# A decoder kernel whose feed-forward routing runs one body later and whose recurrence uses three ScalarE parts a unit

**Profile.** How to read it: one execution, slowest core, us unless ns; L and a number is a source line. 1 busy time by engine, 2 the same in 40 slices (tenths; PEclk the granted TensorE clock), 3 DMA queues, 4 the chain that set the end, 5 groups by cost and what they waited for, 6 DMA issues and landing times. The chain is left out here.

```text
span 2367.5 us, 45696 instructions
## 1 busy us (share of the span) xinstructions
PE 1848.2 (78%) x15381; PEld 1368.2 (58%) x15381; DVE 1283.8 (54%) x4209; ACT 1008.0 (43%) x1768; POOL 632.1 (27%) x708
## 2 busy tenths in 40 slices
PE   6999997899999698677732999999576388872930
PEld 3777675577777577455432999999443244430620
DVE  4666665566666697456552333333388554541138
ACT  2555453465555244443420222222387455551213
POOL 0000000000000011166552333333222125665632
PEclk9999998999999798877766999999777689985975
DMA  3111110111110220111103666666311034211235
GB/s 131 42 29 38 31 31 26 51 45 49 44 33 17 70 75 21 41 51 50 39 32 112 193 189 191 190 194 189 102 54 36 25 105 99 87 43 32 69 92 155
DMA packets 157280, 183.54 MB, mean 78 GB/s; under 512 B 59897, under 2 KB 90213, under 8 KB 156922
## 3 DMA queue, kind: packets, MB, share of 16 engines
q1 hardware_dynamic: 140028, 157.87, 22.8%
q0 software_dynamic: 14848, 20.19, 2.7%
q10 hardware_dynamic: 2304, 4.20, 0.5%
HBM read 112.70 MB, written 37.98 MB: 64 GB/s over the span
## 5 line engine op out<-in xcount | busy, mean ns | idle before, releaser
L1983 POOL DMA_INDIRECT first_out<-gated_y,gated_xs x144 | 139.8, 971 | 281.6 <-DVE gated_y L2087 257.5
L2076 DVE TENSOR_TENSOR gated_hT<-psum,gated_gate 128x512 f32<-128x512 f32 x144 | 99.7, 692 | 207.0 <-PE psum L2019 207.0
L1614 POOL DMA_INDIRECT first_in<-first_rows,first_index x128 | 129.1, 1009 | 104.6 <-DVE first_index L1600 64.4
L1614 POOL DMA_INDIRECT second_in<-second_ticket,second_index x128 | 125.3, 979 | 106.1 <-DVE second_index L1600 65.9
L2019 PE MATMUL psum<-gated_xT,gated_wg 128*128 128x256 f32 x576 | 149.0, 381 | 2.0 <-DMA gated_wu<-in_e_wu 2.0
L2019 PE MATMUL psum<-gated_xT,gated_wu 128*128 128x256 f32 x576 | 148.6, 381 | 0.0
L2031 PEld LDWEIGHTS psum<-gated_wd,gated_hT 128*128 128x128 f32 x1152 | 139.9, 192 | 4.9 <-DVE gated_hT L2076 1.3
L2031 PE MATMUL psum<-gated_wd,gated_hT 128*128 128x128 f32 x1152 | 140.3, 275 | 0.9 <-DVE gated_hT L2076 0.9
L2061 ACT ACTIVATE gated_gate<-psum 128x512 f32<-128x512 f32 x144 | 86.0, 597 | 124.4 <-PE psum L2019 124.4
L259 POOL TENSOR_TENSOR rotary_norm_rstd<-rotary_norm_var,half 128x4 f32<-128x4 f32 x16 | 16.2, 1010 | 386.2 <-DVE rotary_norm_var L214 386.2
L2019 PEld LDWEIGHTS psum<-gated_xT,gated_wu 128*128 128x128 f32 x576 | 110.0, 191 | 15.2
(11 more groups left out here) (420 smaller groups left out, 4576.6 us busy)
## 6 DMA issues: line engine op xcount, KB each, us to landing
gated_wg<-in_e_wg SPq DMA_DIRECT2D x72, 256.0 KB, 3.1
gated_wu<-in_e_wu SPq DMA_DIRECT2D x72, 256.0 KB, 3.5
gated_wd<-in_e_wd SPq DMA_DIRECT2D x72, 256.0 KB, 2.9
gated_xs<-first_in SPq DMA_DIRECT2D x72, 130.0 KB, 2.4
recurrence_picks_rows<-first_out SPq DMA_DIRECT2D x16, 512.0 KB, 3.8
returned<-context_zeros SPq DMA_DIRECT2D x16, 512.0 KB, 5.8
last_rows<-returned SPq DMA_DIRECT2D x16, 512.0 KB, 4.4
strided_cT<-in_ctx_last SPq DMA_DIRECT2D x16, 320.0 KB, 3.3
```

The lines of the kernel that those rows point to most:

```text
L1614: pool.indirect_dma_start(array, bass.IndirectOffsetOnAxis(ap=self.index[q][j][:, k, t:t + 1].bitcast(U32), axis=0), what, None, **bounds) ...
L1983: pool.indirect_dma_start(returned, bass.IndirectOffsetOnAxis(ap=xs[u][:, t, D:D + 1].bitcast(U32), axis=0), y[u % 2][:, t, :], None, boun ...
L2076: dve.tensor_tensor(hT[u % 2][:, 2 * m:2 * m + 2, :].rearrange("p k q -> p (k q)"), up_bank(m), gate[m][:, :], ALU.mult).then_inc(h_ready, 1)
```

**Timings so far.**

| what | value |
|---|---|
| median time of 3 runs | 2369.89 us (2369.77 to 2374.33) |
| the profiled execution's own time | 2369.71 us |
| its span in the profile | 2367.5 us |
| TensorE busy | 1848.2 us (78%) |
| VectorE busy | 1283.8 us (54%) |
| ScalarE busy | 1008.0 us (43%) |
| GpSimd busy | 632.1 us (27%) |
| feed-forward stage, first load to last row sent | about 962 to 1263 us |
| recurrence stage, first combination to last norm | about 1696 to 1887 us |

**Computes.**

```python
# x: the end of layer 0's attention block, then the first mixture's router
ff = relu(x @ ffn_w1 + ffn_b1) @ ffn_w2 + ffn_b2
x = layer_norm(x + ff, ln3_g, ln3_b)          # eps 1e-6, gain and shift ("inner")
x = layernorm(x_before + x)                   # eps 1e-5, no gain ("outer")
logits = x @ Wr                               # 8 experts
top_vals, top_idx = top_k(logits, 2)
rw = softmax(top_vals)                        # two shares a token
...
# the recurrence, written in the reference with logs and cumlogsumexp
hidden, gate = split(x @ W_hg.T + b_hg)       # 192 each
g = where(hidden >= 0, hidden + 0.5, sigmoid(hidden))
h[t] = sigmoid(-gate[t]) * h[t-1] + sigmoid(gate[t]) * g[t]     # h[-1] = g(h0)
x = layernorm(x + h @ W_out.T + b_out)
```

**Modification.** A norm is made for both groups of a body at once: the statistics are still taken for each tile, but the short moment operations and the power on GpSimd are done once on eight columns instead of twice on four. In the feed-forward stage the choice and the assignment of G-2 come after the norms of G-1 on VectorE, TensorE counts the picks of G-2 between the layers of G and the scores of G-1, ScalarE writes the shares of G-2 ahead of the norm of G-1, GpSimd sends G-3 instead of G-2, and `res` has two sets of buffers. In the recurrence the positive branch and its sum are folded into one VectorE operation that reads PSUM (`max(hidden + bias + 0.5, sigmoid(hidden + bias))`), which leaves three activations a unit; combination and input norm run two bodies ahead, the output norm of G is done in body G, and the first-token operations of the units are merged.

```diff
+class PairNorm:
...
+    def moments(self, dve, G):
+        base = G * self.STEPS + 2
+        mean_e, sq_e, mean_o, sq_o = (self.stats[:, :, i] for i in (1, 2, 4, 5))
+        sq, diff, total, between = (self.t[:, i, :] for i in range(4))
+        dve.wait_ge(self.step, base)
+        dve.scalar_tensor_tensor(sq, sq_e, self.eps * D, sq_o, ALU.add, ALU.add)
+        dve.tensor_tensor(diff, mean_e, mean_o, ALU.subtract)
+        dve.tensor_tensor(total, mean_e, mean_o, ALU.add).then_inc(self.step, 1)
+        dve.wait_ge(self.step, base + 1)
+        dve.scalar_tensor_tensor(between, diff, 0.25, diff, ALU.mult, ALU.mult)
+        dve.tensor_scalar(self.center[:, :], total, -0.5 if self.scalar else 0.5, None, ALU.mult).then_inc(self.step, 1)
+        dve.wait_ge(self.step, base + 2)
+        dve.scalar_tensor_tensor(self.var[:, :], sq, 1.0 / D, between, ALU.mult, ALU.add).then_inc(self.var_ready, 1)
+    def on_gpsimd(self, pool, G):
+        pool.wait_ge(self.var_ready, G + 1)
+        pool.tensor_tensor(self.rstd[:, :], self.var[:, :], self.core.half[:, :], ALU.pow).then_inc(self.rstd_ready, 1)
+        if self.scalar:
+            pool.wait_ge(self.rstd_ready, G + 1)
+            pool.tensor_tensor(self.offset[:, :], self.center[:, :], self.rstd[:, :], ALU.mult).then_inc(self.offset_ready, 1)
...
+        res = [[sb(f"res{q}{j}", [P, GC]) for j in range(2)] for q in range(2)]
...
-        outer = [Norm(core, name + f"outer{j}", st, 1e-5, scalar=True) for j in range(2)]
+        inner = PairNorm(core, name + "inner", st, 1e-6, gains[:, 0, :], gains[:, 1, :], scalar=False)
+        outer = PairNorm(core, name + "outer", st, 1e-5)
...
                 def body(n, q):
-                    last, two_ago = before(n, q), (n - 1, q)
+                    last, third = before(n, q), before(n - 1, q)
                     def send(j, k):
-                        if pair_exists(two_ago[0]):
-                            router.send(pool, 2 * (2 * two_ago[0] + q) + j, q, j, dispatched, picks=(k,))
+                        if pair_exists(third[0]):
+                            router.send(pool, 2 * (2 * third[0] + third[1]) + j, third[1], j, dispatched, picks=(k,))
                     send(0, 0)
                     if pair_exists(last[0]):
-                        for j in range(2):
-                            inner[j].on_gpsimd(pool, 2 * last[0] + last[1])
+                        inner.on_gpsimd(pool, 2 * last[0] + last[1])
                     send(0, 1)
                     send(1, 0)
                     if pair_exists(last[0]):
-                        for j in range(2):
-                            outer[j].on_gpsimd(pool, 2 * last[0] + last[1], offset=True)
+                        G = 2 * last[0] + last[1]
+                        if again(G):
+                            for j in range(2):
+                                pool.wait_ge(outer.applied[j], G)
+                        outer.on_gpsimd(pool, G)
                     send(1, 1)
...
+                pair_bodies(pool, body, 2)
+                for q in range(2):
+                    for j in range(2):
+                        router.send(pool, NG - 4 + 2 * q + j, q, j, dispatched)
...
                         if again(G):
                             pe.wait_ge(router.placed, g - 1)
-                        router.turn(pe, g, q, j, route_bank(j), outer[j].applied, G + 1)
+                        router.turn(pe, g, q, j, route_bank(j), outer.applied[j], G + 1)
                     for j in range(2):
                         router.score(pe, 2 * G + j, j, route_bank(j))
+                def count(G):
                     for j in range(2):
...
                 def body(n, q):
+                    last, two_ago = before(n, q), (n - 1, q)
                     if pair_exists(n):
                         layers(2 * n + q)
-                    last = before(n, q)
+                    if pair_exists(two_ago[0]):
+                        count(2 * two_ago[0] + q)
                     if pair_exists(last[0]):
                         route(2 * last[0] + last[1], last[1])
...
+                pair_bodies(pe, body, 2)
+                count(NG // 2 - 1)
...
-                    if pair_exists(two_ago[0]):
-                        router.shares(act, 2 * two_ago[0] + q, q)
                     if pair_exists(n):
                         layers(2 * n + q)
                     if pair_exists(last[0]):
                         first, second = (router.sent_rows[k][last[1]] for k in range(2))
+                        if pair_exists(two_ago[0]):
+                            router.shares(act, 2 * two_ago[0] + q, q)
                         for j in range(2):
                             if pair_exists(last[0] - 1):
                                 router.wait_sent(act, last[0], last[1], j)
-                            outer[j].on_scalar_tiles(act, G, res[j], first[j])
+                            outer.on_scalar(act, G, j, res[last[1]][j], first[j])
...
-                def normalise(G):
...
+                        if not isinstance(G, int) or G > 1:
+                            dve.wait_ge(outer.applied[j], G - 1)
+                        dve.tensor_tensor(res[q][j][:, :], bank(j, OUT), core.Y[:, group(g)], ALU.add).then_inc(res_ready, 1)
...
+                        inner.statistics(dve, j, res[q][j])
+                    inner.moments(dve, G)
+                    for j in range(2):
+                        inner.on_vector(dve, G, j, res[q][j], tiled(res[q][j][:, :]))
+                    for j in range(2):
+                        inner.gain_and_shift(dve, G, j, res[q][j], res[q][j][:, :])
+                    for j in range(2):
+                        dve.wait_ge(inner.shifted[j], G + 1)
+                        dve.tensor_tensor(res[q][j][:, :], res[q][j][:, :], core.X[:, group(2 * G + j)], ALU.add).then_inc(res_ready, 1)
...
+                        outer.statistics(dve, j, res[q][j])
+                    outer.moments(dve, G)
...
+                def assign(n, q):
+                    G = 2 * n + q
+                    router.choose(dve, G, route_bank)
+                    if pair_exists(n - 1):
+                        for j in range(2):
+                            router.wait_sent(dve, n, q, j)
+                    router.assign(dve, G, q, route_bank)
                 def body(n, q):
-                    last = before(n, q)
+                    last, two_ago = before(n, q), (n - 1, q)
                     if pair_exists(last[0]):
-                        G = 2 * last[0] + last[1]
...
-                        router.choose(dve, G, route_bank)
-                        if pair_exists(last[0] - 1):
-                            for j in range(2):
...
+                        assign(*two_ago)
...
+                pair_bodies(dve, body, 2)
+                assign(NG // 4 - 1, 1)
...
         w_hg = sb("w_hg", [P, 2 * RI])
         w_out = sb("w_out", [P, 3, D])
         bias = sb("bias", [P, 2, 2])
-        minus = sb("minus", [P, 2, 2])
...
                 def body(G):
...
+                    if exists(G + 2):
+                        mixed.on_gpsimd(pool, G + 2)
+                    norm.on_gpsimd(pool, G)
+                mixed.on_gpsimd(pool, 0)
+                mixed.on_gpsimd(pool, 1)
...
+                def turn_x(G):
+                    for j in range(2):
+                        pe.wait_ge(mixed.applied[j], G + 1)
                         if not isinstance(G, int) or G > 1:
-                            pe.wait_ge(res_ready, g - 3)
+                            pe.wait_ge(res_ready, 2 * G + j - 3)
+                        elif G == 1:
+                            pe.wait_ge(x_copied, j + 1)
                         for t in range(TG):
                             i = pe.transpose(turn_bank(j)[:, t * P:(t + 1) * P], xs[j][:, t * P:(t + 1) * P], core.ident[:, :])
                         i.then_inc(x_turned, 1)
...
+                def project(G):
+                    for u in range(UNITS):
+                        if u < 2:
+                            pe.wait_ge(x_copied, 2 * G + u + 1)
                         if again(G):
-                            pe.wait_ge(parts_ready, UNITS * (G - 1) + j + 1)
+                            pe.wait_ge(raised, UNITS * (G - 1) + u + 1)
+                            pe.wait_ge(a_ready, UNITS * (G - 1) + u + 1)
                         for bank_of, w in ((hidden_bank, w_hg[:, 0:RI]), (gate_bank, w_hg[:, RI:2 * RI])):
-                            i = pe.matmul(bank_of(j), w[:, 0:P], xT[j][:, :], start=True, stop=True)
+                            if u < 2:
+                                i = pe.matmul(bank_of(u), w[:, 0:P], xT[u][:, :], start=True, stop=True)
+                            else:
+                                for j in range(2):
+                                    i = pe.matmul(bank_of(2)[LO * j:LO * (j + 1), :], w[:, P:RI], xT[j][:, :], start=True,
```

(168 more changed lines are left out.)

84 lines of the change are left out of this document (11 added, 73 removed).

**Forecast.** Both changed stages were taken as bound by loops through several engines, paced by TensorE's loop in feed-forward and VectorE in the recurrence. The sum was 2370 - 31 - 27 = 2312 us, range 2290 to 2335 us.

**Effect.** Run time went down by 2.8%.

The changed kernel takes 2305.47 us (median, 2301.89 to 2307.54) against 2370.44 us before (2369.77 to 2374.33). The ratio is 0.9721, with a 95% interval of 0.9704 to 0.9738. The profiled execution's span went from 2367.5 to 2300.1 us; the one after the change was the fastest of its four (2301.89 us), so its 67.4 us are somewhat more than the 65 us between the medians.

A forecast was written before the change was run, and what follows sets the result against it.

The forecast's parts named there:

- two terms: Feed-forward stage: about 4.4 us gained in each of seven bodies, 31 us, and nothing lost at the longer end.
- The reason given in the prediction: Feed-forward body: VectorE idles 10.05 us until the same rows' scores arrive; the later choice fills that wait with older rows.
- The pace of a feed-forward body: Feed-forward stage: a body falls from 32.9 to 28.5 us, paced by TensorE's loop, above GpSimd's 23 us.
- a loop on TensorE: Feed-forward body: layers, count, about 3.5 us wait while VectorE assigns and frees the routing bank, scores; 28.5 us.
- The end of the stage: Feed-forward stage: 32 sends instead of 16 are left, but GpSimd has caught up, so the gain stays 31 us.
- The recurrence: Recurrence stage: VectorE paces a body at about 17.3 us instead of 21.2; seven bodies gain 3.9 us each, 27 us.
- The other side: Feed-forward: shares before the norm on ScalarE chain route, choice, layers; body about 40 us, time near 2419 us; chance 0.03.

**Why the prediction was right, and which of its steps missed.**

**The direction, the time and the range.** The prediction was 2312 us within 2290 to 2335 us, and the kernel took 2305.5 us. The gain of 65 us was forecast as 58. That the forecast came so near is in part luck: in the feed-forward stage two terms missed, by about 20 and 10 us, with opposite signs.

**The main cause.** The larger part of the gain lies in the feed-forward stage, 39.3 us of a span (the program's extent in the profile) shorter by 67.4 us, and what brings it is the choice of experts a body later. With choice, count, shares and sends put back into their old bodies, and all other parts of the change kept, the stage took 304.4 us, against 302.9 us in the kernel before and 263.6 us after; the kernel then took 2347.7 us. The reason given in the prediction was right: in each body VectorE waited about 10 us for the scores of the rows that it had just normalised. With the older rows' choice in that place the wait is gone.

**The pace of a feed-forward body, the step that missed.** The prediction put a body at 28.5 us, paced by a loop on TensorE (layers, count, a wait of about 3.5 us for the routing bank, scores), with GpSimd below it at 23 us. Over the seven bodies the mean was 25.6 us, with a first one of 16.9 us in which VectorE had nothing yet to choose, and 26.5 us over the bodies that send. TensorE's wait for the bank measured 1.79 to 1.96 us in these bodies. From one body's first turn of routed rows to the next one's TensorE took 24.3 us in one of the shorter bodies, and 28.2 and 30.0 us in the two in which it also waited, 3.37 and 4.00 us, for rows from ScalarE. GpSimd's own work was 24.6 us a body: 16 sends 1.27 us apart, two powers on eight columns that take 1.68 us each, where the kernel before had four on four columns of 1.01 us, and about 0.9 us for the offsets and a longer gap behind them. Two loops of nearly the same length lie side by side, and GpSimd's is the longer; it had 9.8 us of waits for indices left from its first send on. Two more unread powers on GpSimd in each body, 3.4 us, used them up, lengthened the bodies to 28.0 us and the stage by 11.4 us. GpSimd also holds TensorE back: ScalarE wrote the second group's rows 2.3 us after the last send that read their buffer was issued (1103.90 to 1106.24 us), and TensorE waited 3.37 us for them. That a send's completion takes this long is stated in the Trainium skill, "DMA: Bandwidth & Descriptors", section "Anatomy of one DMA — SWDGE (gpsimd) path": a fixed cost of about 2 us, most of it the receipt of the write. The trace agrees, with 2.3 us here. TensorE's delay comes back to GpSimd as a wait for indices; this way round is read from the timeline, and no run with a further buffer set took it apart.

**The end of the stage.** The prediction took 31 us for the stage, 4.4 us in each of seven bodies, and nothing for the longer end, as GpSimd would have caught up by then. It had not, since it had hardly a wait left. Measured are 7.1 us less a body, from 32.7 to 25.6 us, about 50 us in seven bodies, of which 10 us go back: from the last body's first operation on `ffn_res` to the end of the stage it is 69.7 us, where it was 59.7, since two bodies' sends are left at the end instead of one. The two errors have opposite signs, and 31 us stand against 39.3.

**The recurrence.** The prediction gave 27 us, with a body of 17.3 us paced by VectorE. The stage is 26.3 us shorter, and a body takes 17.7 us in the mean (21.2 before) and 17.3 us in the middle of the stage, with VectorE busy for 88% of it. The gain is that of the recurrence's own change: with its old code in the otherwise changed kernel it took 196.2 us, against 194.3 us before and 168.0 us after. The trace fits a pace set by VectorE, though no run slowed VectorE to test it: its work in a body fell from 16.9 to 15.3 us and its idle time from 4.3 to 2.0 us, and ScalarE's waits for the scans, 26.8 us in 120 us before, are no longer among its waits. Whether the two activations fewer or the work run ahead brings more stays open, since no run took them apart.

**The other side.** The prediction feared that the shares, which now stand ahead of the next rows' norm on ScalarE, would tie choice, norm and scores into one chain. ScalarE waited 3.40 us for the choice in one body, and 8.9 us in the three such waits of 120 us. But in that body the offsets of the norm, which it needs next, came only after a further wait of 0.50 us, so the wait for the choice did not lie on the path there.

**What the sum of parts hides.** With the feed-forward part alone the kernel took 2347.1 us, 23.6 us less than before, although its stage was 37.8 us shorter. The stages outside the two took 14.2 us more with the same code, and why is open; the largest single piece is a body behind the recurrence in which VectorE stood still for 2.98 us with nothing in the profile to wait for, about 7 us in all. The changed kernel's own untouched stages came out 1.8 us shorter than before (+0.8 and -2.6), so its gain is that of its two stages.

**What to carry to other kernels.**

When an engine waits in every body for something made from what it has itself just produced, give it the older rows' work in that place; look first whether the other engines' loops leave room, because the next limit may lie close (here 24.6 us on GpSimd beside about 24.3 us on TensorE, where a body had been 32.7 us). Judge a part of a change by the length of its own stage in the trace as well as by the kernel's time, since stages of the same code moved by up to 14 us in all between builds. In this kernel a buffer that a send reads is written again only when the send has landed, 2.3 us after its issue, so a deeper pipeline may want one buffer set more if the writer is not to wait; that was not tried here.

**What the runs showed of the hardware.**

- A power on GpSimd took 1.01 to 1.07 us on 128 x 4 and 1.64 to 1.75 us on 128 x 8. One on eight columns for both groups saved about 0.3 us against two on four, not half.
- With the feed-forward part alone VectorE stood still once for 2.98 us with nothing in the profile to wait for, in code that ran without a gap in the changed kernel. The stall is seen in the one execution that was profiled; the four times of that kernel lie within 0.8 us.
- Behind that stall TensorE was idle for 5.92 us, up to 1924.99 us. Its granted clock was 1.00 (2.4 GHz) up to 1922 us, 0.50 (1.2 GHz) from 1924 to 1928 us, and 1.00 again from 1930 us. In the changed kernel it was 1.00 in the same place (1885 to 1895 us), behind an idle time of 1.49 us.
- An indirect send's buffer was free to be written 2.3 us after the issue of the send (1103.90 to 1106.24 us), and sends back to back were issued 1.27 to 1.28 us apart.
